# Moving the transposes and the routing product of an earlier batch within the first head group of a batch

**Profile.** One profiled execution on the slowest core, in us unless ns is written; L12 is line 12 of the kernel. 1 busy time (PEld: TensorE's weight loads), 2 busy tenths in 40 slices (PEclk: granted clock), 3 DMA queues, 4 the chain that ended last, 5 costly groups with the idle time before them and its releaser, 6 DMA issues.

```text
span 1358.2 us, 39788 instructions
## 1 busy us (share of the span) xinstructions
PE 1207.6 (89%) x14648; PEld 1114.4 (82%) x14649; DVE 837.5 (62%) x2226; ACT 443.8 (33%) x805; POOL 589.8 (43%) x694
## 2 busy tenths in 40 slices
PE   5989999999999999999986179999999999999920
PEld 3878988888889888898875179999999999999920
DVE  5676887887978879688885633333333333333336
ACT  2443444334444344344422122222222222222200
POOL 3444457365653656445633410324151350507544
PEclk9989999999999999999987579999999999999975
DMA  4410021030130300302003401212122121214338
GB/s 162 140 50 5 2 92 44 2 102 33 33 103 2 102 33 15 121 2 87 33 22 125 142 29 39 103 39 102 45 92 99 39 102 64 77 35 132 96 111 263
DMA packets 70209, 99.14 MB, mean 73 GB/s; under 512 B 6545, under 2 KB 62497, under 8 KB 68817
## 3 DMA queue, kind: packets, MB, share of 16 engines
q1 hardware_dynamic: 51472, 58.25, 13.4%
q0 software_dynamic: 8256, 29.76, 6.4%
q10 hardware_dynamic: 10368, 9.44, 2.0%
HBM read 60.55 MB, written 36.88 MB: 72 GB/s over the span
## 4 chain that ended last, share of the span: by engine, by line
PE 80%; POOL 6%; DVE 5%; issue 4%; ACT 2%; DMA 2%; SPq 1%; POOLq 0%; ACTq 0%; DVEq 0%
PE pM L1240 12%; PE pA L951 11%; PE pA L1227 10%; PE pS L1227 10%; PE pA L968 10%; PE pM L1082 7%; PE pY L1041 5%; PE pS L973 4%; PE pY L1251 4%; PE pM L1072 1%; POOL h L568 1%; POOL h L565 1%; PE pM L1207 1%; POOL YT L656 1%; PE pM L1101 1%
## 5 line engine op out<-in xcount | busy, mean ns | idle before, releaser
L683 ACT ACTIVATE work<-pA 128x512 f32<-128x512 f32 x224 | 132.5, 596 | 244.1 <-PE pA L951 133.3
L1733 DVE TENSOR_TENSOR YT<-pS,YT 128x704 f32<-128x704 f32 x72 | 64.2, 891 | 200.7 <-ACT YT L893 200.7
L951 PE MATMUL pA<-hT_h,big 128*128 128x512 f32 x512 | 170.6, 399 | 2.3 <-DVE big L1538 1.2
L1240 PE MATMUL pM<-big,hT_h 128*128 x864 | 160.0, 286 | 6.0 <-issue 4.0
L1227 PE MATMUL pA<-big,hC_h 128*128 x576 | 147.4, 338 | 1.1 <-DVE hC_l L1720 1.1
L1240 PEld LDWEIGHTS pM<-big,hT_h 128*128 128x128 f32 x864 | 134.6, 188 | 12.0 <-issue 9.9
L1227 PE MATMUL pS<-big,hC_h 128*128 x576 | 139.5, 324 | 0.0
L1356 DVE STREAM_TRANSPOSE AT<-sm 32x256 f32<-32x256 f32 x256 | 111.2, 434 | 43.5 <-PE pY L1041 37.4
L893 ACT ACTIVATE YT<-pA 128x704 f32<-128x704 f32 x72 | 54.7, 759 | 210.8 <-PE pS L1227 210.8
L1240 PE MATMUL pM<-big,hT_l 128*128 x432 | 121.3, 281 | 0.0
L951 PEld LDWEIGHTS pA<-hT_h,big 128*128 128x128 f32 x512 | 96.1, 188 | 27.7 <-issue 2.8
(11 more groups left out here) (229 smaller groups left out, 2974.1 us busy)
## 6 DMA issues: line engine op xcount, KB each, us to landing
expert_rows<-zrow SPq DMA_DIRECT2D x8, 1152.0 KB, 6.8
YT<-dispatched_rows SPq DMA_DIRECT2D x72, 128.0 KB, 2.1
expert_rows<-YT ACTq DMA_DIRECT2D x72, 128.0 KB, 1.7
work<-w POOLq DMA_DIRECT2D x6, 1408.0 KB, 7.3
x_sb<-x SPq DMA_DIRECT2D x8, 512.0 KB, 7.5
xr<-x SPq DMA_DIRECT2D x8, 512.0 KB, 8.1
rows<-mod_rows SPq DMA_DIRECT2D x8, 512.0 KB, 8.7
x_after_attention<-x SPq DMA_DIRECT2D x8, 512.0 KB, 3.1
```

What stands on the lines that cost most here:

```text
L683: nc.scalar.activation(dst, src, ACT.Copy).then_inc(s_pe, 1)
L951: last = mm(pA[:, (KD + 7 * g + i) % 2, :], still, moving, start=(k == 0 and m == 0), stop=(k == KD - 1 and m == 2))
L1240: last = mm(pXY[:, 1, 0:D], still, moving, start=(c == 0 and m == 0), stop=(c == FC - 1 and m == 2))
L1733: v.tensor_tensor(hh[:, :, :], p13[1][:, :, 0:FF // 2], gg[:, :, :], ALU.mult).then_inc(s_mu, 1)
```

**Timings so far.**

| what | value |
|---|---|
| median of 3 runs | 1358.69 us (1355.99 to 1370.32) |
| the profiled execution | 1359.93 us, span 1358.2 us |
| TensorE matmuls (PE) busy | 1207.6 us, 89% |
| VectorE (DVE) busy | 837.5 us, 62% |
| GpSimd (POOL) busy | 589.8 us, 43% |
| ScalarE (ACT) busy | 443.8 us, 33% |
| chain that ended last | PE 80%, POOL 6%, DVE 5%, issue 4%, ACT 2%, DMA 2% |
| window 352 to 434 us (about one batch) | PE busy 80.27 us, DVE 68.79, POOL 47.17, ACT 34.79, granted clock 1.00 |

**Task.**

```python
h = _layernorm(x) * (1 + ca) + sa
x = x + ga * attention(h)            # q, k, v; block scores on several pooled levels; output projection
h = _layernorm(x) * (1 + cb) + sb    # "the normalised rows", h2 in the kernel
x = x + gb * experts(h)

# inside experts():
scores = softmax(h @ router_w)       # "the routing product", 256 -> 8
expert_weights, expert_idx = top_k(scores, 2)
hid = gelu(h @ w1) * (h @ v1)        # per expert
out = sum(expert_weights * (hid @ w2)[expert_idx]) + bias
```

**Change tried.** In TensorE's program the transposes of the normalised rows of batch b-2 come behind the first part of the value projection of batch b instead of ahead of it, and the routing product comes behind the second part instead of between the scores and the second part. In ScalarE's program the copies of the transposed rows come behind the eviction of the first value projection instead of ahead of it. The instructions are the same.

```diff
@@ ScalarE, group0(b) @@
                     copy(hC_h[:, :, :], hC[:, :, :], s_hch)
+                if head(b):
+                    evac_v(b, 0, 0)
                 if late(b):
                     h2_copies(b - 2)
                 if head(b):
-                    evac_v(b, 0, 0)
                     both_exps(step, 0)
                     evac_v(b, 0, 1)
                     evac_v(b, 0, 2)
@@ TensorE, group0(b) @@
                 if head(b):
                     heads_qk(b, 0)
+                if head(b):
+                    heads_v(b, 0, (0,))
                 if late(b):
                     transposed_h2(b - 2)
                 if head(b):
-                    heads_v(b, 0, (0,))
                     scores(b, 0)
+                    heads_v(b, 0, (1,))
                 if late(b):
                     route(b - 2)
                 if head(b):
-                    heads_v(b, 0, (1, 2))
+                    heads_v(b, 0, (2,))
                 if tail(b):
                     products(b - 1, GROUPS - 1)
```

**Outcome.** Change in run time: -0.6%.

| | before | changed |
|---|---|---|
| median | 1360.95 us (1355.22 to 1375.42, 20 runs) | 1354.8 us (1351.2 to 1359.71, 20 runs) |
| ratio, 95% interval | 1 | 0.994 (0.9917 to 0.9963) |
| span of the profiled execution | 1358.2 us | 1354.6 us |
| mean granted clock of the profiled execution | 0.947 | 0.944 |
| PE busy | 1207.6 us | 1208.3 us |

The kernel is faster by 0.6%, about 8 us by the ratio (5 to 11) and 6 by the medians. The traced execution of the changed kernel had a lower mean clock (0.944) than its 20 runs on average (0.9467), so what is counted in its trace need not be typical of every run.

A forecast was written before the change was run, and what follows sets the result against it. The order of TensorE's own work was taken to set the pace, busy about 80 of 82 us a batch. Filling six waits gave 6 x 1.2 = 7.2 us, slightly less at two tight places: 1351.5 us, between 1346 and 1359.

The forecast's parts named there:

- The wait and what fills it: TensorE's transposes wait for GpSimd's rows, 7.6 us in six batches; the first value projection, 1.50 us, fills it whole.
- The total: Over six batches, 6 x 1.2 = 7.2 us saved, with a little lost on two tight places, giving 1351.5 us.
- "Just in time" for the pooled rows: Last value projection would start at 370.58, just after VectorE's low half of the pooled rows is done at 370.54.
- the other tight place: TensorE's counting product needs VectorE's choice, done at 374.25; it would come at 374.86.
- The routing product as a neutral move, and the clock as a constant: In TensorE's order, the change adds and removes no work; the sum gives the routing product's move and the clock no term.
- The rival named for the other side, a later count: Later copies and routing product delay VectorE's choice and the count, net 1.1 us in six batches, near 1365 us; no separate chance.

**Why the prediction was right in its total and wrong in one step.**

The measured cause has two parts. TensorE's wait for GpSimd's rows, six times about 1.27 us, is gone, and a wait of 0.2 us a batch came in its place: 7.6 - 1.2 = 6.4 us. And this was won because the later routing product held the granted clock about where it was (a mean of 0.9461 and 0.9455 over the runs of the kernel before in two later timings, 0.9467 over those of the changed one); with the transposes moved alone the wait was gone too, the mean clock was 0.9424, and the kernel took 0.9985 of the time before. For the whole change the medians differ by 6.15 us, and the ratio of 0.994 stands for 8.2 us with 5 to 11 as its interval.

- **The wait and what fills it: right.** The prediction put the wait at 7.6 us in six batches and had the first value projection, 1.50 us long, cover it. In the changed kernel's trace the total fell from 11.3 us in seven waits to a single one of 3.7 us in the drain, where the last batches are routed behind the last projections.
- **The total: right, with luck.** 1351.5 us was forecast from a time before of 1358.7, 0.5% less, within 1346 to 1359; 1354.8 us was measured, 0.6% less by the ratio to the kernel before. The sum held only the wait, and the wait alone did not bring this gain; the second move, which stood in the sum at nothing, made it come out.
- **"Just in time" for the pooled rows: a little off.** The prediction left 0.04 us between VectorE's low half of the pooled rows and the projection that reads it and allowed for a small loss. It was 0.2 us in each of six batches, 1.2 us in all. The counting product, which was named as the other tight place, did not wait in these batches.
- **The routing product as a neutral move, and the clock as a constant: wrong.** The step that failed is the claim that the moves shift work and nothing else, so that only the wait enters the sum. With the transposes moved alone, the waits were gone and the kernel still took 0.9985 of the time before (0.9962 to 1.0007). In its trace the granted clock fell to 0.5 in five of six first groups, four times for 3.4 us and once for 6.8, against two of six before; three successive batches with a 3.4 us fall took 85.84 to 85.86 us, three of the kernel before without a fall 85.65 to 85.83. Shortening GpSimd's work in the kernel before (the added shift left out for 384 of 512 rows), with no reordering at all, took the same waits away and ended at 0.9987, again with five falls. So most of the time of the wait taken away went into a slower clock. As an estimate, the mean clock over all runs, lower by 0.0037 with the transposes moved alone, stands for about three falls more (0.0013 each), some 4.5 us of the 7.6 at 1.5 us a fall; the measured gain is 2.0 us (from a loss of 1.0 to a gain of 5.2).
- **What the second move does.** With the routing product moved alone the waits stayed, no first group had a fall, the mean clock rose from 0.9461 to 0.9502, and the kernel took 0.9978 of the time before (0.9961 to 0.9995). It puts twelve matmuls of 256 columns between the scores, made of 64x32 blocks, and the routing product, which moves 8 columns a matmul. The two moves together are worth more than the first because the second keeps the clock up, so that the wait's time is really won. With the routing product moved and GpSimd's work shortened in the same way, the transposes in their old place, the kernel took 0.9915 of the time before (0.9888 to 0.9942): the gain does not need the transposes' new place, only that the wait is gone and the routing product stands later.
- **What the change left.** Its profiled execution still had three falls, each at the last value projection behind the routing product and the 0.2 us wait. With VectorE's pooled rows made 0.4 us sooner that wait and the first groups' falls were gone, and the kernel took 0.9907 of the time before (0.9879 to 0.9935), 84.28 us a batch against 86.14 to 86.19 with a fall.
- **The rival named for the other side, a later count, did not come about.** ScalarE's later copies and the later routing product did not delay the count: it started at 373.21 us in the batch read, 2.3 us after VectorE's choice had ended at 370.89.

On the clock the Trainium skill says, in "TensorE: Matmul & The Clock Gate", section "What's actually happening", that the gate sets the clock by how busy the engine has been of late and has two levels only. The traces agree on the levels: those seen are 1.00 and 0.5. By the profile's busy time they do not show the rest: PE was busy for 12.50 of 12.50 us in the five stretches of the kernel with the transposes moved alone in which the clock fell, and just as busy in four of the kernel with the pooled rows made sooner, in which it did not. The section "A second HAM failure mode: psum-queue depth-cycling" of the same page of the Trainium skill ties such swings, in another kernel, to short idle times between groups of matmuls. The 0.2 us waits of the changed kernel fit that, but the kernel with the transposes moved alone does not. What stood ahead of the falls there was a row of small matmuls without any idle time.

Why a fall comes in one batch and not in the next of the same trace (three of six in the changed kernel, all six with the 0.2 us wait) was not settled, nor why taking a wait away ahead of an unmoved routing product brings more falls. Neither was it settled whether the 0.2 us wait alone brings a fall: the kernel with the routing product moved and GpSimd shortened, and the changed kernel with GpSimd shortened, idle 0.15 us at the same place in nine of their twelve first groups and have no fall.

**What to carry to other kernels.**

When a wait is taken off the engine that sets the pace, look at the granted clock in the same stretch before and after: here 1.27 us won in a batch went into a fall that cost 1.5 us, until the block products and the 8-column ones were pulled apart. Where such small matmuls stand in a row, it is worth trying to put wider ones between them, even where nothing waits; here the falls of these groups were absent in four of five traces with twelve matmuls of 256 columns in between, and for other kernels that is not shown. A removed wait can be tried from two sides, by reordering the consumer and by shortening the producer; that both gave nearly the same here, 0.9985 and 0.9987, showed that it was not the reordering that lost the gain.

**What the runs showed of the hardware.**

The granted clock fell to half for about 3.4 us in stretches where TensorE was never idle by the trace (12.50 of 12.50 us busy). With the transposes moved alone, the engine had made eight transposes, two sets of 64 block products (each opened by one matmul of 256 columns) and most or all of sixteen matmuls of 8 columns each, one behind the other, when the clock fell or up to 1.0 us before. Pairs of 256-column matmuls then took 0.63 us in place of 0.40. With twelve 256-column matmuls between the block products and the 8-column ones, four traces (the routing product moved alone; the change with GpSimd shortened; the change with the pooled rows first; the routing product moved and GpSimd shortened) show no such fall in their 24 first groups. The fifth kernel with that order, the change itself, shows three in six, at its 0.2 us wait, which the other three have as well. A busy TensorE is not what sets these apart: the kernel with the pooled rows first is busy for 12.50 of 12.50 us in four of its first groups and the clock stays at 1.00. Outside the first groups three traces (the kernel before; the change with the pooled rows first; the routing product moved and GpSimd shortened) show one fall in the second group of batch 2, behind the block products of that group and an idle time of 1.1 to 1.3 us among them; four other traces idle there for 1.0 to 1.1 us and have no fall.
